# First quarter's B and C rows by DMA instead of TensorE, and the first MLP's weights loaded in fifteen parts

## The chip, the cores and the metric

The kernel runs on one core of a Trainium2 chip. The metric is the device time of one execution in microseconds (us). Before the change three runs gave 525.49, 527.42 and 527.47 us, a median of 527.42 us.

## The reference

Two layers follow each other. Each is a gated state-space block (Mamba style) driven by a context, and a gated MLP; x is (4, 256, 256), the context (4, 256, 128). Cut to what matters here:

```python
x = in_proj_w @ ctx                        # (256 channels, L) per batch element
u = silu(causal_conv4(x) + conv_b)
dt_lo, Bm, Cm = split(x_proj_w @ u)        # 8, 16 and 16 rows
delta = softplus(dt_proj_w @ dt_lo + dt_proj_b)
for t in range(L):                         # 16 states n per channel
    state = state * exp(delta[t] * A) + (delta[t] * u[t]) * Bm[t]
    y[t] = sum_n(state * Cm[t])
y = (y + D * u) * silu(z)                  # z from the normalised x; added to x with a tanh gate
```

The MLP of layer 0 is a mixture of experts: eight experts and a shared one, each 176 wide, all computed as one product 1584 wide, with the two best experts per token weighted by a router. The MLP of layer 1 is 2048 wide with packed 4-bit weights that are unpacked in the kernel. Both end in x + tanh(g) * mlp(norm(x)).

## The kernel before, in words

Tokens (1024) are cut into two halves of 512. Two layers by two halves make four quarters ph = 0 to 3 (the first quarter is ph 0). Channels (256) lie on 128 partitions in two groups j = 0, 1. Every engine walks through one list of steps, `ORDER` (L129 to L192), and does its own part of each: `i` is the input projection, `c` the convolution, `p` the projections to dt, B and C, `z` the layernorm, `s<n>.<j>` one state of the scan, `gate` the end of a block, `x` the layernorm and router ahead of an MLP, `up`, `tanh`, `mul`, `cb` and `down` one tile of an MLP, `post` its end. The list fixes the order in every engine's queue; semaphores do the rest.

State s (0 to 63, sixteen to a quarter) goes through four engines. ScalarE (ACT) makes dA = exp(delta * A) into a PSUM bank per j (L783). VectorE (DVE) makes dBu = du * B for both j (L1064), then one scan per j (L1071). GpSimd (POOL) multiplies by C into hC (L940). TensorE (PE) adds the hC up in PSUM by an identity matrix (L573). dA of the next state waits for the scan of this one.

B and C of a state are one row of 512 tokens each, which all 128 partitions need. In quarters 1 to 3 the 32 rows go to DRAM (`write_rows`, L413), and for each state SyncE (SP) issues two DMAs that read one row 128 times, into three rotating buffers Bs and Cs (`spread`, L418), two states ahead. In quarter 0 PE does it: `broadcast` (L544) multiplies by a column of a picking matrix, B into the PSUM banks DN, which dBu reads from there, C into a passing bank PB, which ACT copies to Cs (`copy_row`, L768). The rows for that are split into a high and a low part in `bc` (L760 on ACT, L1039 on DVE).

The first MLP's weights (`w_sb`, 4.7 MB in four DMAs, L407 to L411) are issued at the very start, ahead of the first chunk of packed weights (`load_chunk(0)`, L464). The first `up` waits for all of them (L646). SP issues all DMAs in order; a wait of SP holds all that is behind it.

The convolution of a quarter is eight matmuls with diagonal weights for each j, a Silu on ACT behind it (L743). Silu, Softplus and Exp each need their own table on ACT; a change of table is an ACT_TABLE_LOAD.

Of the kernel before, what the change touches and what calls it, by code (L numbers as in the profile page):

```python
# [25 lines left out]
P = 128  # L26
# [13 lines left out]
PH = 4  # L40
# [66 lines left out]
def fills(s):  # L107

    return len([q for q in range(DS, s + 1) if q % RBC == s % RBC])
# [14 lines left out]
def tile_of(fi):  # L124
# [47 lines left out]
up3.12 tanh3.12 mul3.12 gate3.0 gate3.1 split40
up3.13 tanh3.13 mul3.13 split41 gate3.2 gate3.3
up3.14 tanh3.14 mul3.14 split42 down3.12 down3.13 down3.14 x4.0 x4.1
up3.15 tanh3.15 mul3.15 split43
up4.0 tanh4.0 mul4.0 down3.15 post3.0 post3.1 split44 dsplit4.0
up4.1 tanh4.1 mul4.1 split45 down4.0 dsplit4.1
up4.2 tanh4.2 mul4.2 split46 dsplit4.2 down4.1
up4.3 tanh4.3 mul4.3 split47 down4.2 dsplit4.3
up4.4 down4.3 tanh4.4 mul4.4 split48 dsplit4.4  # L180
up4.5 tanh4.5 mul4.5 split49 dsplit4.5 down4.4
up4.6 tanh4.6 mul4.6 down4.5 split50 dsplit4.6
up4.7 tanh4.7 mul4.7 split51 down4.6 dsplit4.7
up4.8 down4.7 tanh4.8 mul4.8 split52 dsplit4.8
up4.9 down4.8 tanh4.9 mul4.9 split53 dsplit4.9
up4.10 tanh4.10 mul4.10 down4.9 split54 dsplit4.10
up4.11 tanh4.11 down4.10 mul4.11 split55 dsplit4.11
up4.12 tanh4.12 mul4.12 down4.11 split56 dsplit4.12
up4.13 down4.12 tanh4.13 mul4.13 split57 dsplit4.13
up4.14 tanh4.14 mul4.14 dsplit4.14 down4.13  # L190
up4.15 tanh4.15 mul4.15 down4.14 dsplit4.15 down4.15 post4.0 post4.1
# [37 lines left out]
def banks_of(order):  # L229
# [3 lines left out]
    for what, *at in order:  # L233
        if what == "lead" and at[0] == 0:
            keys += [(n, "C") for n in range(LEAD)]
        elif what == "gate" and at[1] == 2:
            keys += [(at[0], "gT", b) for b in range(HB)]
        elif what == "pre" and at[1] == 1:
            keys += [(at[0], "xT", hk) for hk in range(2)]
        elif what == "pre" and at[1] in (2, 4):  # L240
            keys.append((at[0], "logit" if at[1] == 2 else "c"))
        elif what == "scan" and at[1] == 0 and at[0] + LEAD < DS:
            keys.append((at[0] + LEAD, "C"))
# [12 lines left out]
def flamingo_kernel(nc, x, ctxT, inT, xpT, dtT, evec, gains, w1T, w3T, w2T, gwT, bias, pkG, pkU, pkD,  # L256
# [5 lines left out]
    with ctx:  # L262
# [48 lines left out]
        bc = low_high[:, 0:HT]  # L311
# [19 lines left out]
        with nc.sbuf_tensor("early", [P, 6, NJ, HT], F32) as early:  # L331
# [16 lines left out]
        pick_f = thf[:, 0:32]  # L348
# [25 lines left out]
        names = """consts_ready taps_ready xin_ready xs_ready xc_ready conv_done u_ready xd_ready hi_ready bc_ready  # L374
            dtr_ready ud_ready delta_ready du_ready b_cast c_cast c_copied dA_ready
# [17 lines left out]
        def _(sp):  # L393
# [5 lines left out]
            sp.dma_start(pick_f[:, :], iota32).then_inc(ld_p, 16)  # L399
# [7 lines left out]
            sp.dma_start(w13_sb[:, 0:2, :], w1T.rearrange("(k p) f -> p k f", p=P)).then_inc(ld_w, 16)  # L407
            sp.dma_start(w13_sb[:, 2:4, :], w3T.rearrange("(k p) f -> p k f", p=P)).then_inc(ld_w, 16)
            full = NF0 // P
            sp.dma_start(w2_sb[:, 0:full, :], w2T[0:full * P, :].rearrange("(t p) h -> p t h", p=P)).then_inc(ld_w, 16)  # L410
            sp.dma_start(w2_sb[0:NF0 - full * P, full, :], w2T[full * P:NF0, :]).then_inc(ld_w, 16)  # L411

            def write_rows(ph):  # L413

                sp.wait_ge(hi_ready, ph + 2)
# [71 lines left out]
            sp.wait_ge(rows_written, 16 * (PH - 1))  # L487
# [3 lines left out]
        def _(pe):  # L491
# [35 lines left out]
            def prep(ph, st):  # L527
                ly = ph // 2
                if st == 0:

                    xd = passing((ph, "x"), hi_ready, ph + 2)
# [5 lines left out]
                elif st == 1:  # L537
                    pe.wait_ge(hi_ready, ph + 2 if ph else 1)
# [4 lines left out]

            def broadcast(s):  # L544

                if s == 0:
                    pe.wait_ge(bc_ready, 1)
                    pe.wait_ge(pick_ready, 1)

                if s >= 2:  # L550
                    pe.wait_ge(dBu_ready, s - 1)
                nc.tensor.matmul(DN[s % 2][:, :], pick[BC0:P, s:s + 1].broadcast_to([P - BC0, P]), bc[BC0:P, :],  # L552
                                 start=True, stop=True).then_inc(b_cast, 1)
                nc.tensor.matmul(passing((s, "C"), c_copied, s + 1)[:, :],
                                 pick[BC0:P, DS + s:DS + s + 1].broadcast_to([P - BC0, P]), bc[BC0:P, :],
                                 start=True, stop=True).then_inc(c_cast, 1)
# [734 lines left out]
```

## Time and profile before

| | |
|---|---|
| profiled execution | 527.28 us, span 525.4 us |
| median of three runs | 527.42 us |
| PE | 483.4 us busy (92%) |
| DVE | 395.2 us (75%) |
| POOL | 298.9 us (57%) |
| ACT | 281.5 us (54%) |
| DMA | 45.98 MB, mean 88 GB/s |

The busy time of PE contains waiting between pipelined matmuls, as their ends are modelled. The times in the rows are in us from the start of the span. An fp32 matmul is recorded as two instructions.

### The profile page before, as it was taken

How to read it: one execution, taken by the hardware profiler on the slowest of the kernel's cores; microseconds unless marked ns; L12 is line 12 of the kernel's file. 1: busy time of each engine (PE TensorE's matmuls, PEld its weight loads, DVE VectorE, ACT ScalarE, POOL GpSimd, SP SyncE). 2: the span in 40 equal slices, each digit the busy share in tenths (PEclk: the TensorE clock that was granted, in tenths of full speed). 3: DMA queues.
4: the chain of work that ended last, by engine and by line, in shares of the span. 5: the costliest groups of instructions: out<-in, count | busy, mean ns of one | idle time of the engine just before them, and what ended most of it. 6: DMA issues, size and time to landing. Idle time of an engine off the chain costs nothing. (4 is left out here: it accounts for less than half of the span.)

```text
span 525.4 us, 4960 instructions
## 1 busy us (share of the span) xinstructions
PE 483.4 (92%) x1392; PEld 253.3 (48%) x1392; DVE 395.2 (75%) x505; ACT 281.5 (54%) x450; POOL 298.9 (57%) x267
## 2 busy tenths in 40 slices
PE   4869999639999999899999999799999998999995
PEld 2323444234434444344434444355655655788883
DVE  3568776788799898997997998897898964444442
ACT  3796868252346444343245623556789843555552
POOL 0135554572978667581766785675666763444540
PEclk9888999958999999999999999989999999999997
DMA  7900000312445444232544432132434300100001
GB/s 237 348 5 0 2 0 20 100 64 75 124 140 166 139 94 168 82 100 61 179 138 130 161 129 70 62 100 80 118 123 115 86 1 0 41 0 1 0 0 41
DMA packets 29098, 45.98 MB, mean 88 GB/s; under 512 B 4968, under 2 KB 10776, under 8 KB 29072
## 3 DMA queue, kind: packets, MB, share of 16 engines
q1 hardware_dynamic: 29072, 45.67, 28.2%
q8 instruction: 11, 0.18, 0.1%
q14 instruction: 15, 0.12, 0.1%
HBM read 44.38 MB, written 1.28 MB: 87 GB/s over the span
## 5 line engine op out<-in xcount | busy, mean ns | idle before, releaser
L940 POOL TENSOR_TENSOR hC<-hs,Cs 128x512 f32<-128x512 f32 x128 | 183.0, 1445 | 96.9 <-DVE hs L1071 71.6
L1071 DVE TENSOR_TENSOR_SCAN hs<-dA,dBu 128x512 f32<-128x512 f32 x128 | 151.4, 1213 | 19.7 <-ACT dA L783 14.1
L783 ACT ACTIVATE dA<-delta,nA 128x510 f32<-128x510 f32 x128 | 86.9, 687 | 85.1 <-DVE hs L1071 84.7
L573 PE MATMUL Y<-hC,id_sb 128*128 128x512 f32 x256 | 122.2, 604 | 2.2 <-POOL hC L940 2.0
L657 PE MATMUL PB<-xT,wr 128*128 128x512 f32 x384 | 99.6, 409 | 4.0 <-DVE thf L1160 2.5
L653 PE MATMUL PB<-early,w_sb 128*128 128x512 f32 (+1 forms) x208 | 96.5, 608 | 3.9 <-DVE thf L1160 2.1
L657 PEld LDWEIGHTS PB<-xT,wr 128*128 128x128 f32 x384 | 72.6, 191 | 26.8 <-issue 10.0
L690 PE MATMUL DN<-act_t,w_sb 128*128 128x512 f32 (+1 forms) x168 | 77.8, 595 | 0.6 <-POOL act_t L972 0.6
L573 PEld LDWEIGHTS Y<-hC,id_sb 128*128 128x128 f32 x256 | 47.2, 191 | 62.4 <-issue 53.0
L1064 DVE TENSOR_TENSOR dBu<-du,Bs 128x1024 f32<-128x1024 f32 x48 | 67.2, 1400 | 2.7 <-DMA Bs<-rows 2.6
L653 PEld LDWEIGHTS PB<-early,w_sb 128*128 128x128 f32 (+1 forms) x208 | 38.7, 190 | 55.4 <-issue 47.6
L952 POOL TENSOR_TENSOR wr<-wG,wr 128x256 fp32r<-128x256 f32 x32 | 27.7, 865 | 60.3 <-ACT wr L863 60.3
L972 POOL TENSOR_TENSOR act_t<-thf,cbs 128x512 f32<-128x512 f32 x22 | 37.4, 1698 | 26.1 <-DMA cbs<-rows 13.5
L690 PEld LDWEIGHTS DN<-act_t,w_sb 128*128 128x128 f32 (+1 forms) x168 | 31.4, 190 | 38.5 <-issue 35.2
L885 ACT ACTIVATE thf<-PB 128x512 f32<-128x512 f32 (+1 forms) x26 | 15.4, 593 | 50.8 <-PE PB L653 30.1
L1172 DVE TENSOR_TENSOR act_t<-thf,PB 128x512 f32<-128x512 f32 x32 | 21.9, 684 | 23.4 <-PE PB L657 15.6
L1150 DVE TENSOR_TENSOR low_high<-act_t,low_high 128x512 fp32r<-128x512 f32 x16 | 17.4, 1087 | 24.2 <-ACT low_high L872 24.1
L887 ACT ACTIVATE thf<-PB 128x512 f32<-128x512 f32 x32 | 19.2, 599 | 20.1 <-PE PB L657 19.9
L693 PE MATMUL DN<-low_high 128*128 128x512 f32 x96 | 24.8, 393 | 2.0 <-DVE low_high L1150 2.0
L1160 DVE SCALAR_TENSOR_TENSOR thf<-thf,PB 128x512 f32<-128x512 f32 (+1 forms) x26 | 17.5, 674 | 10.2 <-ACT thf L885 10.0
L783 ACT ACT_TABLE_LOAD x19 | 24.4, 1283 | 0.3
L1064 DVE TENSOR_TENSOR dBu<-du,DN 128x1024 f32<-128x1024 f32 x16 | 19.2, 1197 | 3.4 <-PE DN L552 3.4
(124 smaller groups left out, 476.4 us busy)
## 6 DMA issues: line engine op xcount, KB each, us to landing
Bs<-rows SPq DMA_DIRECT2D x48, 256.0 KB, 3.7
Cs<-rows SPq DMA_DIRECT2D x48, 256.0 KB, 4.1
cbs<-rows SPq DMA_DIRECT2D x8, 256.0 KB, 3.5
w_sb<-in_w1T SPq DMA_DIRECT2D x1, 1584.0 KB, 8.5
w_sb<-in_w3T SPq DMA_DIRECT2D x1, 1584.0 KB, 12.0
w_sb<-in_w2T SPq DMA_DIRECT2D x1, 1536.0 KB, 15.5
x_sb<-in_x SPq DMA_DIRECT2D x1, 1024.0 KB, 7.3
pk<-in_pkG SPq DMA_DIRECT2D x4, 256.0 KB, 2.5
```

What stands on the lines that cost most here:

```text
L573: nc.tensor.matmul(Y[j][:, :], id_sb[:, :], hC[:, j, s % RC, :], start=False, stop=(n == DS - 1)).then_inc(y_done[j], 1)
L653: mm = nc.tensor.matmul(bank[0:rows, :], w13_sb[:, 2 * which + hk, t * P:t * P + rows], xF[:, k % 2, hk, :], start=(hk == 0), stop=(hk == 1))
L657: mm = nc.tensor.matmul(bank[0:rows, :], wr[:, fi % RW, w, 2 * which + hk, 0:rows], xT[:, k % 2, v, hk, :], start=(hk == 0 and n == 0), st ...
L690: mm = nc.tensor.matmul(DN[hm][:, :], w, act_t[0:rows, fi % 2, :], start=(t == 0), stop=(t == last))
L693: mm = nc.tensor.matmul(DN[hm][:, :], vr[:, w, hm * P:(hm + 1) * P], a_parts[v], start=(t == 0 and n == 0), stop=(t == last and n == 2))
L783: nc.scalar.activation(dA[j][:, :].rearrange("p (b l) -> p b l", b=HB)[:, :, 1:L], delta[:, ph % 2, j, :].rearrange("p (b l) -> p b l", b= ...
L940: nc.gpsimd.tensor_tensor(hC[:, j, s % RC, :], hs[:, s % RH, j, :], Cs[:, s % RBC, :], ALU.mult).then_inc(hc_ready, 1)
L952: ins = nc.gpsimd.tensor_tensor(wr[:, fi % RW, 1, a, :], src, wr[:, fi % RW, 0, a, :].bitcast(F32), ALU.subtract)
L972: nc.gpsimd.tensor_tensor(act_t[:, fi % 2, :], thf[:, :], cbs[:, g % RG, :], ALU.mult).then_inc(act0_ready, 1)
L1064: nc.vector.tensor_tensor(dBu[:, s % RU, :, :], du[:, ph % 2, :, :], row.unsqueeze(1).broadcast_to([P, NJ, HT]), ALU.mult).then_inc(dBu_re ...
L1071: nc.vector.tensor_tensor_scan(hs[:, s % RH, j, :], dA[j][:, :], dBu[:, s % RU, j, :], 0.0, ALU.mult, ALU.add).then_inc(h_ready, 1)
L1172: nc.vector.tensor_tensor(act_t[:, fi % 2, :], thf[:, :], up3[:, :], ALU.mult).then_inc(act1_ready, 1)
```

## The change

- B and C of quarter 0 go through DRAM and `spread` like those of the other quarters. `broadcast`, `copy_row`, the picking matrix (its load, its cast), `bc` and the waits on them are taken out.
- The weights of the first MLP are loaded in fifteen parts, one behind the spread at each of the states 0 to 14: eight parts of 396 KB for w1 and w3, six of 256 KB and one of 48 KB for w2.
- `write_gates`, which writes to the DRAM rows of quarter 0, also waits until all row DMAs of quarter 0 have landed.
- `ORDER` is relaid. The sequence ahead of the first scan and the places of the steps among the states and the MLP tiles change; the set of steps is the same.

```diff
 def fills(s):
-    return len([q for q in range(DS, s + 1) if q % RBC == s % RBC])
+    return s // RBC + 1
...
-i0.0 i0.1 c0.0 c0.1 i1.0 i1.1 z0.0 p0.0 p0.1 z0.1 z0.2 c1.0 c1.1 p0.2 z0.3 lead0 p1.0 s0.0 s0.1 s1.0 p1.1 s1.1
-   s2.0 p1.2 s2.1 s3.0 s3.1 s4.0 s4.1 i2.0 s5.0 s5.1 c2.0 s6.0 s6.1 i2.1 s7.0 s7.1 c2.1 s8.0 s8.1 i3.0 s9.0 s9.1
+i0.0 i0.1 c0.0 c0.1 i1.0 i1.1 p0.0 z0.0 z0.1 z0.2 z0.3 c1.0 c1.1 p0.1 p0.2 lead0 p1.0 s0.0 s0.1 s1.0 p1.1 s1.1
+   s2.0 p1.2 s2.1 s3.0 s3.1 s4.0 i2.0 s4.1 s5.0 s5.1 c2.0 i2.1 s6.0 s6.1 s7.0 s7.1 c2.1 i3.0 s8.0 s8.1 s9.0 s9.1
    c3.0 i3.1 s10.0 s10.1 s11.0 s11.1 c3.1 s12.0 s12.1 s13.0 s13.1 s14.0 s14.1 s15.0 s15.1 gate0.0 gate0.1
-   gate0.2 gate0.3 lead1 s16.0 x1.0 s16.1 x1.1 s17.0 s17.1 x1.2 s18.0 x1.3
-up1.0 tanh1.0 mul1.0 x1.4 s18.1 cb1.0
-up1.1 tanh1.1 s19.0 down1.0 s19.1 z1.0 mul1.1 z1.1 cb1.1
+   gate0.2 gate0.3 lead1 s16.0 x1.0 s16.1 x1.1 s17.0 s17.1 s18.0 x1.2 x1.3
+up1.0 tanh1.0 mul1.0 x1.4 s18.1 s19.0 cb1.0
+up1.1 tanh1.1 s19.1 z1.0 z1.1 down1.0 z1.2 mul1.1 cb1.1
...
-            sp.dma_start(pick_f[:, :], iota32).then_inc(ld_p, 16)
...
-            sp.dma_start(w13_sb[:, 0:2, :], w1T.rearrange("(k p) f -> p k f", p=P)).then_inc(ld_w, 16)
-            sp.dma_start(w13_sb[:, 2:4, :], w3T.rearrange("(k p) f -> p k f", p=P)).then_inc(ld_w, 16)
-            full = NF0 // P
-            sp.dma_start(w2_sb[:, 0:full, :], w2T[0:full * P, :].rearrange("(t p) h -> p t h", p=P)).then_inc(ld_w, 16)
-            sp.dma_start(w2_sb[0:NF0 - full * P, full, :], w2T[full * P:NF0, :]).then_inc(ld_w, 16)
+            def load_weights(n):
+                full = NF0 // P
+                if n < 8:
+                    w, f = [w1T, w3T][n // 4], slice(n % 2 * NF0 // 2, (n % 2 + 1) * NF0 // 2)
+                    k = n // 2 % 2
+                    sp.dma_start(w13_sb[:, n // 2, f], w[k * P:(k + 1) * P, f]).then_inc(ld_w, 16)
+                elif n < 14:
+                    t = slice(2 * (n - 8), 2 * (n - 7))
+                    sp.dma_start(w2_sb[:, t, :], w2T[t.start * P:t.stop * P, :].rearrange("(t p) h -> p t h", p=P)).then_inc(ld_w, 16)
+                else:
+                    sp.dma_start(w2_sb[0:NF0 - full * P, full, :], w2T[full * P:NF0, :]).then_inc(ld_w, 16)
...
             def spread(s):
                 ph, n = divmod(s, DS)
                 if n == 0:
-                    sp.wait_ge(rows_written, 16 * ph)
-                sp.wait_ge(dBu_ready, s - RBC + 1)
+                    sp.wait_ge(rows_written, 16 * (ph + 1))
+                if s >= RBC:
+                    sp.wait_ge(dBu_ready, s - RBC + 1)
                 sp.dma_start(Bs[:, s % RBC, :], rows[ph, n:n + 1, :].broadcast_to([P, HT])).then_inc(b_filled[s % RBC], 16)
-                sp.wait_ge(hc_ready, 2 * (s - RBC) + 2)
+                if s >= RBC:
+                    sp.wait_ge(hc_ready, 2 * (s - RBC) + 2)
                 sp.dma_start(Cs[:, s % RBC, :], rows[ph, DS + n:DS + n + 1, :].broadcast_to([P, HT])).then_inc(c_filled[s % RBC], 16)
...
             for what, *at in order:
-                if what == "prep" and at[1] == 0 and at[0]:
+                if what == "prep" and at[1] == 0:
                     write_rows(at[0])
-                elif what == "scan" and at[1] == 0 and (ahead(at[0], LEAD) or 0) >= DS:
+                elif what == "scan" and at[1] == 0 and ahead(at[0], LEAD):
                     spread(at[0] + LEAD)
-                elif what == "lead" and at[0]:
+                if what == "scan" and at[1] == 0 and at[0] < 15:
+                    load_weights(at[0])
+                elif what == "lead":
                     for n in range(LEAD):
                         spread(at[0] * DS + n)
...
             def scan(s, j):
                 ph = s // DS
                 if j == 0:
-                    if ph == 0:
-                        dve.wait_ge(b_cast, s + 1)
-                        row = DN[s % 2][:, :]
-                    else:
-                        dve.wait_ge(b_filled[s % RBC], 16 * fills(s))
-                        row = Bs[:, s % RBC, :]
+                    dve.wait_ge(b_filled[s % RBC], 16 * fills(s))
+                    row = Bs[:, s % RBC, :]
```

## Rows read from the trace of the kernel before

**Rows 1.** Windows: stretch, length, then PE, PEld, DVE, ACT, POOL busy (instructions), clock, DMA.
```profile
124.00:375.00 251.00, 242.43 (x631) 111.66 (x630) 220.93 (x279) 116.00 (x178) 167.88 (x125) 0.99 0.39 118
450.00:520.00 70.00, 67.85 (x294) 53.92 (x293) 29.91 (x34) 36.36 (x79) 31.81 (x44) 0.99 0.02 8
```
**Rows 2.** Waits of DVE, 26 to 100 us: who waited, for whom; total, times, longest.
```profile
DVE hs L1071 <- ACT dA L783: 13.8, 6, 3.5
```
**Rows 3.** Timeline of DVE: start, duration, operation, count, idle time before it.
```profile
52.11 2.34 DVE L1071 TENSOR_TENSOR_SCAN hs<-dA,dBu 128x512 f32<-128x512 f32 x2
...
55.65 2.34 DVE L1071 TENSOR_TENSOR_SCAN hs<-dA,dBu 128x512 f32<-128x512 f32 x2
...
61.73 2.34 DVE L1071 TENSOR_TENSOR_SCAN hs<-dA,dBu 128x512 f32<-128x512 f32 x2 [2.63 <-ACT dA L783]
...
97.04 2.34 DVE L1071 TENSOR_TENSOR_SCAN hs<-dA,dBu 128x512 f32<-128x512 f32 x2
...
142.31 2.34 DVE L1071 TENSOR_TENSOR_SCAN hs<-dA,dBu 128x512 f32<-128x512 f32 x2
...
146.11 1.22 DVE L1071 TENSOR_TENSOR_SCAN hs<-dA,dBu 128x512 f32<-128x512 f32 x1
```
**Rows 4.** Timeline of ACT and DVE, 17 to 32 us.
```profile
17.76 0.60 ACT L758 ACTIVATE sp_q<-PB 128x512 f32<-128x512 f32 x1 [0.60 <-PE PB L534]
18.38 0.59 ACT L760 ACTIVATE low_high<-PB 64x512 fp32r<-64x512 f32 x1
...
23.52 1.28 ACT L743 ACT_TABLE_LOAD   x1
26.25 0.69 ACT L743 ACTIVATE u<-PB,ev 128x512 f32<-128x512 f32 x1 [1.44 <-PE PB L523]
...
28.30 1.07 ACT L773 ACTIVATE Cs<-PB 128x512 f32<-128x512 f32 x2
...
31.41 1.23 DVE L1071 TENSOR_TENSOR_SCAN hs<-dA,dBu 128x512 f32<-128x512 f32 x1 [3.52 <-ACT dA L783]
```
**Rows 5.** Timeline of ACT, 55 to 61 us, around the Silu of c2.0.
```profile
55.19 1.28 ACT L743 ACT_TABLE_LOAD   x1
58.44 0.69 ACT L743 ACTIVATE early<-PB,ev 128x512 f32<-128x512 f32 x1 [1.97 <-PE PB L523]
59.10 0.60 ACT L773 ACTIVATE Cs<-PB 128x512 f32<-128x512 f32 x1
59.71 1.28 ACT L783 ACT_TABLE_LOAD   x1
```
**Rows 6.** Line L1064, dBu: count, shortest, median and longest in ns.
```profile
L1064 DVE TENSOR_TENSOR dBu<-du,Bs x48: 1192/1381/2018, 106.9 to 422.6; 128x1024 f32<-128x1024 f32 x48
L1064 DVE TENSOR_TENSOR dBu<-du,DN x16: 1195/1196/1222, 26.7 to 95.8; 128x1024 f32<-128x1024 f32 x16
```
**Rows 7.** Timeline of PE: the first two tiles of `up`.
```profile
118.37 6.00 PE L653 MATMUL PB<-early,w_sb 128*128 128x512 f32 x8
...
128.08 3.60 PE L653 MATMUL PB<-early,w_sb 128*128 128x512 f32 x8
```
**Rows 8.** DMA: issue to landing of rows and Bs, SP's weight issue, two windows.
```profile
rows<-sp_q SPq DMA_DIRECT2D x3, 64.0 KB, 1.6
...
DMA to landing us min/median/max: 3.0/3.7/5.4
...
9.06 9.02 SPq L411 DMA_DIRECT2D w_sb<-in_w2T  x1
...
202.00:203.00 1.00, 1.00 (x3) 0.38 (x2) 0.00 (x0) 0.00 (x0) 0.94 (x1) 1.00 0.44 125
205.00:206.00 1.00, 1.00 (x3) 0.38 (x2) 1.00 (x2) 0.17 (x1) 0.00 (x0) 1.00 1.07 414
```
**Rows 9.** Windows of the scan in quarter 0, columns as in rows 1.
```profile
38.00:40.00 2.00, 2.00 (x4) 0.50 (x3) 1.64 (x2) 1.46 (x3) 0.95 (x2) 0.50 0.00 0
94.00:96.00 2.00, 1.33 (x3) 0.30 (x2) 2.00 (x3) 0.82 (x2) 1.29 (x2) 1.00 0.29 75
```

More of the change, by code:

```diff
@@ new lines @@
+up1.3 tanh1.3 s22.0 down1.2 s22.1 mul1.3 cb1.3
+up1.4 s23.0 tanh1.4 s23.1 s24.0 p2.0 mul1.4 cb1.4 s24.1 s25.0
+up1.5 tanh1.5 s25.1 s26.0 s26.1 p2.1 down1.3 mul1.5 cb1.5 down1.4 deq0
+up1.6 tanh1.6 s27.0 s27.1 mul1.6 cb1.6
+up1.7 tanh1.7 s28.0 s28.1 mul1.7 cb1.7 z1.3 down1.5 unpack1 p2.2
+up1.8 s29.0 tanh1.8 s29.1 s30.0 mul1.8 cb1.8 down1.6 down1.7 deq1
+up1.9 tanh1.9 down1.8 s30.1 mul1.9 cb1.9 s31.0
+up1.10 s31.1 gate1.0 lead2 s32.0 down1.9 s32.1 tanh1.10 s33.0 gate1.1 mul1.10 cb1.10 s33.1 gate1.2 gate1.3
@@ new lines @@
+up1.11 tanh1.11 x2.0 mul1.11 s34.0 down1.10 down1.11 s34.1 s35.0 s35.1 x2.1 s36.0 s36.1
+up1.12 tanh1.12 s37.0 mul1.12 x2.2 s37.1 x2.3
+up2.0 unpack2 tanh2.0 mul2.0 x2.4 cb2.0 down1.12 post1.0 s38.0 post1.1 s38.1 s39.0 s39.1
+up2.1 tanh2.1 down2.0 mul2.1 cb2.1
+up2.2 tanh2.2 down2.1 deq2 mul2.2 cb2.2
+up2.3 tanh2.3 s40.0 s40.1 mul2.3 z2.0 unpack4 cb2.3
+up2.4 tanh2.4 mul2.4 p3.0 down2.2 p3.1 down2.3 deq4 z2.1 s41.0 z2.2 cb2.4
+up2.5 tanh2.5 s41.1 s42.0 mul2.5 cb2.5
+up2.6 s42.1 tanh2.6 unpack3 s43.0 mul2.6 down2.4 down2.5 deq3 p3.2 cb2.6
@@ new lines @@
+up3.2 tanh3.2 down3.1 s55.0 unpack9 mul3.2 split30
+up3.3 tanh3.3 down3.2 deq9 mul3.3 split31
+up3.4 tanh3.4 s55.1 s56.0 down3.3 mul3.4 split32
+up3.5 tanh3.5 down3.4 unpack6 s56.1 z3.0 mul3.5 z3.1 deq6 z3.2 split33
+up3.6 tanh3.6 s57.0 unpack10 s57.1 s58.0 mul3.6 down3.5 split34
+up3.7 down3.6 deq10 tanh3.7 mul3.7 split35
+up3.8 z3.3 tanh3.8 s58.1 unpack7 s59.0 down3.7 mul3.8 deq7 split36
+up3.9 tanh3.9 s59.1 s60.0 down3.8 s60.1 mul3.9 split37
+up3.10 tanh3.10 unpack11 s61.0 mul3.10 down3.9 deq11 split38
@@ L179 @@
[L179 to L184, printed above, removed]
+up4.1 tanh4.1 down4.0 mul4.1 split45 dsplit4.1
+up4.2 tanh4.2 down4.1 mul4.2 split46 dsplit4.2
+up4.3 down4.2 tanh4.3 mul4.3 split47 dsplit4.3
+up4.4 tanh4.4 mul4.4 down4.3 split48 dsplit4.4
+up4.5 tanh4.5 mul4.5 down4.4 split49 dsplit4.5
@@ L233, in banks_of @@
     for what, *at in order:
-        if what == "lead" and at[0] == 0:
-            keys += [(n, "C") for n in range(LEAD)]
-        elif what == "gate" and at[1] == 2:
+        if what == "gate" and at[1] == 2:
             keys += [(at[0], "gT", b) for b in range(HB)]
@@ L430, in write_gates @@
                 sp.wait_ge(cT_ready, k)
+                for n in range(RBC):
+                    sp.wait_ge(b_filled[n], 16 * fills(DS - 1 - (DS - 1 - n) % RBC))
+                    sp.wait_ge(c_filled[n], 16 * fills(DS - 1 - (DS - 1 - n) % RBC))
                 sp.dma_start(rows[0, (k - 1) * E:k * E, :], cT[:, :]).then_inc(gates_written, 16)
@@ L537, in prep @@
                 elif st == 1:
-                    pe.wait_ge(hi_ready, ph + 2 if ph else 1)
+                    pe.wait_ge(hi_ready, ph + 1)
                     for j in range(NJ):
@@ L542, in prep @@
                                          start=True, stop=True).then_inc(dtr_ready, 1)
[L544 to L556, printed above, removed]
             def sum_state(s, j):
@@ L584, in scan @@
             def scan(s, j):
-                if j == 0 and s + LEAD < DS:
-                    broadcast(s + LEAD)
                 if j:
@@ L645, in up @@
                 if fi == 0:
[L646 removed]
+                    pe.wait_ge(ld_w, 16 * 15)
                 if k > 2:
@@ L706, in post @@
                     mm.then_inc(oTT_ready, 1)
-            def lead(ph):
-                if ph == 0:
-                    for s in range(LEAD):
-                        broadcast(s)
-            work = {"inp": inp, "conv": conv, "prep": prep, "lead": lead, "scan": scan, "gate": gate, "pre": pre, "up": up,
+            work = {"inp": inp, "conv": conv, "prep": prep, "scan": scan, "gate": gate, "pre": pre, "up": up,
                     "down": down, "post": post}
@@ L788, in lead @@
                     act.wait_ge(consts_ready, 1)
-                    for s in range(LEAD):
-                        copy_row(s)
                 for j in range(NJ):
@@ L795, in scan @@
                 ph, n = divmod(s, DS)
-                if j == 0 and s + LEAD < DS:
-                    copy_row(s + LEAD)
                 if ahead(s, 1):
@@ L1011, in _ @@
                     nc.vector.tensor_scalar(nA[:, :, :, :], nA[:, :, :, :], -1.0, None, ALU.mult).then_inc(consts_ready, 1)
-            nc.vector.tensor_copy(pick[:, :], pick_f[:, :]).then_inc(pick_ready, 1)
             dve.wait_ge(tg_ready, 1)
@@ L1034, in prep @@
             def prep(ph, st):
-                if st == 1 and ph == 0:
-                    dve.wait_ge(hi_ready, 2)
-                    low = bc[96:P, :]
-                    nc.vector.tensor_tensor(low, sp_q[96:P, :], low.bitcast(F32), ALU.subtract).then_inc(bc_ready, 1)
-                elif st == 2 and ph == 0:
-                    dve.wait_ge(bc_ready, 1)
+                if st == 2 and ph == 0:
                     for j in range(NJ):
```

110 lines of the change are left out of this document (32 added, 78 removed).

## The prediction, made before the change was run

> **What bounds the kernel now.** I read the table by stretches first [rows 1]. From 124 us to the end TensorE (PE) is busy in 242 of 251 us, then 67.9 of 70. Its busy time includes waiting between pipelined matmuls, but it hardly ever stands still, so behind the first up tile the order of PE's work sets the end, and whatever brings that tile forward brings the end forward by as much. That is my first choice: I price only what lies ahead of the first up tile, which starts at 118.37 us [rows 7], and treat the rest as shifted.
>
> Ahead of it lies the first quarter's scan: 16 states, each on VectorE (DVE) a dBu and two scans. The timeline of DVE shows two paces [rows 3]: undisturbed, one state takes 55.65 - 52.11 = 3.54 us, and that is DVE back to back. Where ScalarE (ACT) is late with dA, the gap is longer, as at 61.73 after 2.63 us of waiting. The waits of DVE up to 100 us say how much this is in all [rows 2]: 13.8 us in six waits for dA, the longest of 3.5 us being the first scan's, so about 10.3 us in the other five. The scan starts at 31.41 us [rows 4], its last pair at 97.04 us [rows 3]. From there a serial chain of 21 us (gate, layernorm, transposes) leads to the first up; it keeps its steps.
>
> So the quarter is a DVE line with holes that ACT makes, and ACT's holes come from table loads and from PE.
>
> **The start.** Before the first scan ACT now spends 0.59 us on the copy into bc (L760), 1.28 us on the table load at 23.52, 1.44 us waiting for the second half-conv and 1.07 us on two Cs copies [rows 4], 4.4 us in all. The copies go with the broadcasts. The load goes because z0.3 (a Silu) now stands while Silu's table is still loaded, and p0.1's Softplus follows both Silus. The wait goes because p0.1's dt matmuls no longer stand ahead of that conv on PE, which now starts right behind p0.0. Against this, dBu of state 0 still needs du, made behind the second delta; I estimate that it ends 0.4 us later than ACT alone would allow. Sum: **-4.0 us**, first scan at about 27.4.
>
> What replaces the broadcast must be there by then. The rows are written when sp_q is, at 17.76 + 0.60 = 18.36 us [rows 4]. The write lands 1.6 us after its issue, a Bs row 3.7 us (3.0 to 5.4) after its own [rows 8], so with some 0.8 us of issuing B of state 0 is there at about 24.5 (26.2 at the worst), and du only at about 26.1. Cover: 1.6 us; at the worst 0.1 us is lost. This needs SP to be free at 18.36. Now it is held 9.02 us at the last weight load (L411) [rows 8], and chunk 0's nine loads come after that. With the weights out of the way these are issued from about 7.5 us on, and SP waits in write_rows(0) with only the spreads behind it. In the same queue the new write_rows(0..1) stand ahead of spread(2): SP sits there until ACT has copied sp_q for quarter 1, just behind the two first dA, about 28.7; B of state 2 then lands at about 33, wanted at 33.6. Tight, but at 5.4 us only 1.2 us are lost.
>
> **The pace.** dBu reads its row from SBUF and no longer from PSUM. A quarter-1 stretch with nothing else on DVE has 146.11 - 142.31 = 3.79 us per state [rows 3], against 3.54: **+0.25 x 15 = +3.75 us**. Between bounds of 0 (a dBu that meets no GpSimd work) and 0.8 (the longest dBu from SBUF took 2.02 us against a constant 1.20 from PSUM, [rows 6]) per state I take this one, as it is the same loop undisturbed. GpSimd's two hC of a state lie inside that same loop, so it stays off the path. The Trainium skill's GPSIMD Engine Reference, Specifications, says that GpSimd shares its SBUF interfaces with VectorE and contends with instructions that have two SBUF inputs; that speaks against moving the row to SBUF, and the trace agrees, with 1.20 us for every dBu from PSUM and up to 2.02 us from SBUF [rows 6].
>
> **The holes.** Four half-convs of quarters 2 and 3 (counted from 0) lie in this scan. At the first, ACT leaves dA at 55.19 for a table load, waits 1.97 us for PE, does the Silu, copies a Cs row and loads the table back, until 60.99: 5.8 us [rows 5]. Without the copy (0.60) and the PE wait that is 3.2 us, with the xin copy that the new order puts beside it about 3.85. DVE can go without ACT for 3.79 + 1.45 (one state and the next dBu) less two dA of 0.69, about 3.85. So a hole closes if PE has the conv ready. PE loses two broadcast matmuls per state, but the conv still stands behind a state's sums, which wait for hC; by my count of the new order two of the four convs come about 1.1 us late and two don't. The rest of the 10.3 us, at quarter 1's Softplus, closes, as ACT has no rows to copy there. So 2.2 us of 10.3 stay: **-8.1 us**. Bounds: -10.3 (all close) and 0 (all stay).
>
> **At no cost.** The 32 broadcast matmuls, 16 Cs copies, the pick cast and load, and bc's subtraction are in the terms above or beside other work. Each state adds SP one or two row issues and a weight issue, under 0.6 us each; SP has 3.79 us. B of state s+3 is issued about 8 us before dBu wants it, C likewise, against 5.4 us for the longest landing [rows 8]. The weights go out behind states 0 to 14, the last at about 84 us, and the first up tile wants them at about 110. write_gates' new waits on the row semaphores are met 20 us before they are reached. The relaid order behind the first up changes no PE work; it can win at most PE's idle time there, 8.6 + 2.2 us [rows 1], and could lose as much. I take 0, plus or minus 3.
>
> **Sum.** -4.0 - 8.1 + 3.75 = -8.35 us. The profiled execution took 527.28 us (a span of 525.4 and 1.9 around it), 0.14 below the median of 527.42; 527.28 - 8.35 = **518.9 us**.
>
> **Rivals.**
> 1. The rows come too late, because 256 KB for B, 256 for C and 396 for weights share one queue per state. They need 908 KB / 3.79 us = 240 GB/s; below that rate the queue sets the pace of the first eight states. Against it: Bs and Cs rows queued back to back moved at 414 GB/s [rows 8]. For it: three microseconds earlier, with other transfers in the queue, it was 125 GB/s [rows 8], at which a state takes 7.3 us: 8 x 3.5 = 28 us more than forecast, **547 us**. Chance 0.06. The Trainium skill's DMA: Bandwidth & Descriptors (Rules for kernel authors) asks for 1 MiB or more per DMA, which the split weights no longer are, and its Bandwidth table gives 138 GB/s for 64 KB; at that rate a state would take 6.6 us and the time would be an estimated 541 us. The row of 414 GB/s, from transfers of 256 KB, speaks against that rule here.
> 2. PE's clock. PE has less to do in the quarter. At 38 to 40 us, behind the lull around the first scan, it was granted 1.2 GHz, though busy for 2.00 of 2 us; at 94 to 96 us it kept 2.4 GHz with 1.33 of 2 us [rows 9]. The new load looks like the latter. If the clock is low at all four convs, each takes 6.00 instead of 3.60 us (eight matmuls of 512 columns at either level, [rows 7]): 9.6 us back, **528.5 us**, no change. Chance 0.07.
> 3. The new order loses behind the first up what the quarter won: a gain of under 2.6 us is left (chance 0.08, about 526), or a loss beyond that (0.05, about 531).
> 4. The start is not won, as rows or SP are late there: 518.9 + 4.0 = **522.9 us**; with some holes left, up to 524.7. Chance 0.13.
> 5. All holes close and the order saves PE's idle time too: below 516. Chance 0.06.
>
> **Chances and range.** The forecast, 516 to 522, has 0.55. What a measurement of this kernel can tell from no change is about 0.5%, 2.6 us. Faster by more: 0.55 + 0.13 + 0.06 = 0.74; within: 0.07 + 0.08 = 0.15; slower: 0.06 + 0.05 = 0.11. From 514 to 527 lie the forecast, rival 4 and most of 3's first half and of 5, about 0.8.
>
> **What will show it.** The first scan at about 27.4 us; undisturbed states 3.79 us apart; DVE's waits for dA in the quarter about 2 us and none for Bs; last pair at about 88.7; first up at about 110, and from there to the end about as long as now. Wrong if Bs or Cs appear among the waits, if PE's clock stays at half past 45 us, or if the stretch behind the first up changes its length by over 3 us.

## The result and the profile after

The changed kernel took **512.72 us** (median of four runs, 510.98 to 516.05) against 526.88 beside it: a ratio of 0.9719 [0.9687, 0.9750]. Run twice more unchanged, each time beside the kernel before on one chip, it gave 0.9741 [0.9714, 0.9768] (514.85 us) and 0.9749 [0.9723, 0.9775] (514.17 us). So the gain is some 14 us where 8.35 was forecast, and the time lies below the range. The profiled execution took 516.05 us (span 514.3), the longest of its four. The times in the table are each from one profiled execution.

| us from the start | before | after | again (experiment 1) | again (experiment 7) |
|---|---|---|---|---|
| first scan starts | 31.41 | 27.93 | 27.38 | 27.07 |
| last pair of the quarter starts | 97.04 | 87.31 | 86.03 | 85.74 |
| first up starts | 118.37 | 108.66 | 107.38 | 107.08 |
| from there to the end of the span | 407.0 | 405.6 | 405.7 | 401.9 |

The waits of DVE from 20 to 100 us, kernel after (who waited, for whom: total, times, longest):

```profile
DVE du L1002 <- ACT delta L744: 5.0, 1, 5.0
DVE xn L1051 <- PE Y L566: 2.0, 2, 1.6
DVE x_sb L1059 <- PE PB L593: 0.9, 1, 0.9
DVE dBu L1018 <- DMA Bs<-rows: 0.4, 1, 0.4
```

The 13.8 us of waiting for dA [rows 2] are gone: ACT's dA is not in the list. A row from DRAM was late once, by 0.4 us. In the two repeats of this kernel it is the other way round: no row is late, and one wait for dA of 0.4 us is there, behind quarter 1's Softplus. The timeline of DVE, kernel after (start, duration, operation, count, idle time before it), at the start of the scan and in an undisturbed part:

```profile
25.20 1.29 DVE L1002 TENSOR_TENSOR du<-u,delta 128x512 f32<-128x512 f32 x2 [5.02 <-ACT delta L744]
26.60 1.23 DVE L1018 TENSOR_TENSOR dBu<-du,Bs 128x1024 f32<-128x1024 f32 x1
27.93 2.34 DVE L1025 TENSOR_TENSOR_SCAN hs<-dA,dBu 128x512 f32<-128x512 f32 x2
...
34.47 2.21 DVE L1018 TENSOR_TENSOR dBu<-du,Bs 128x1024 f32<-128x1024 f32 x1 [0.39 <-DMA Bs<-rows]
...
45.24 2.34 DVE L1025 TENSOR_TENSOR_SCAN hs<-dA,dBu 128x512 f32<-128x512 f32 x2
47.50 1.45 DVE L1018 TENSOR_TENSOR dBu<-du,Bs 128x1024 f32<-128x1024 f32 x1
49.04 1.22 DVE L1025 TENSOR_TENSOR_SCAN hs<-dA,dBu 128x512 f32<-128x512 f32 x1
```

ACT ahead of the first scan, in the same kernel:

```profile
21.98 0.67 ACT L726 ACTIVATE u<-PB,ev 128x512 f32<-128x512 f32 x1
...
23.18 1.28 ACT L744 ACT_TABLE_LOAD   x1
```

The second half-conv's Silu waits for nobody any more and needs no table load of its own [rows 4]; the next load is Softplus's. The first scan follows du, not the row, and state follows state at 49.04 - 45.24 = 3.80 us, against 3.54 before [rows 3]. Where quarter 2's first half-conv (the convolution of one j) goes through ACT, which took 5.8 us before [rows 5], the timeline of ACT now reads:

```profile
52.12 1.28 ACT L726 ACT_TABLE_LOAD   x1
53.41 0.69 ACT L726 ACTIVATE early<-PB,ev 128x512 f32<-128x512 f32 x1
54.00 0.59 ACT L717 ACTIVATE xin<-PB 128x512 f32<-128x512 f32 x1
54.61 1.28 ACT L755 ACT_TABLE_LOAD   x1
55.90 1.30 ACT L755 ACTIVATE dA<-delta,nA 128x510 f32<-128x510 f32 x2
```

That is 55.90 - 52.12 = 3.78 us, and DVE does not notice. No bracket stands behind the Silu: PE had the half-conv ready, as its own timeline shows (kernel after):

```profile
46.33 1.12 PE L566 MATMUL Y<-hC,id_sb 128*128 128x512 f32 x2 [1.07 <-POOL hC L905]
47.85 1.10 PE L526 MATMUL PB<-xin,wU 128*128 128x512 f32 x2 [0.40 <-ACT xin L717]
48.78 2.72 PE L530 MATMUL PB<-xin,wU 128*128 128x510 f32 x6
```

The sums in the first line still wait, 1.07 us for hC, but the conv behind them ends at 51.50, before ACT starts its table load. Two windows of the kernel after (stretch, length, PE, PEld, DVE, ACT, POOL busy, granted clock, DMA share, GB/s):

```profile
30.00:45.00 15.00, 12.63 (x24) 4.43 (x22) 14.33 (x12) 9.94 (x14) 11.63 (x8) 0.89 0.63 222
45.00:90.00 45.00, 38.34 (x86) 15.28 (x85) 43.58 (x36) 30.70 (x40) 40.79 (x25) 1.00 0.68 220
```

From 45 to 90 us DVE is busy in 43.58 of 45 us, and PE had its full clock of 2.4 GHz. DMA moved 220 GB/s there. A stretch as long, and about as far behind the first up, as that of [rows 1], in the same columns:

```profile
114.40:365.40 251.00, 244.54 (x635) 112.42 (x633) 223.89 (x281) 119.48 (x183) 164.05 (x126) 0.99 0.39 119
```

PE is busy for 2.1 us more of it than before (242.43), at the same clock.

### The profile page after: what moved, and what is told of

Read it like the earlier page. It is cut to its first block and busy times, and to the rows that moved or that the text cites. A ratio compares the mean times of both kernels' runs of the same rounds, so it can differ in the third digit from the quotient of the medians.

```text
span 514.3 us, 4913 instructions
## 1 busy us (share of the span) xinstructions
PE 471.9 (92%) x1360; PEld 248.6 (48%) x1360; DVE 399.4 (78%) x503; ACT 274.6 (53%) x435; POOL 308.9 (60%) x267
## 5 line engine op out<-in xcount | busy, mean ns | idle before, releaser
L905 POOL TENSOR_TENSOR hC<-hs,Cs 128x512 f32<-128x512 f32 x128 | 197.7, 1559 | 77.2 <-DVE hs L1025 38.3
L644 PE MATMUL PB<-early,w_sb 128*128 128x512 f32 (+1 forms) x208 | 98.2, 617 | 3.5 <-DVE xT L1069 1.9
L648 PE MATMUL PB<-xT,wr 128*128 128x512 f32 x384 | 98.5, 405 | 2.2 <-DVE xT L1069 1.0
L1018 DVE TENSOR_TENSOR dBu<-du,Bs 128x1024 f32<-128x1024 f32 x64 | 91.8, 1435 | 1.8 <-DMA Bs<-rows 1.6
L648 PEld LDWEIGHTS PB<-xT,wr 128*128 128x128 f32 x384 | 71.5, 188 | 24.7 <-issue 7.3
L937 POOL TENSOR_TENSOR act_t<-thf,cbs 128x512 f32<-128x512 f32 x22 | 35.3, 1604 | 29.0 <-DMA cbs<-rows 12.1
L853 ACT ACTIVATE thf<-PB 128x512 f32<-128x512 f32 (+1 forms) x26 | 15.4, 593 | 47.7 <-PE PB L644 34.3
L681 PEld LDWEIGHTS DN<-low_high 128*128 128x128 f32 x96 | 18.2, 191 | 6.5 <-POOL low_high L924 2.7
```

The costliest lines, as they stand in the source:

```text
L644: mm = nc.tensor.matmul(bank[0:rows, :], w13_sb[:, 2 * which + hk, t * P:t * P + rows], xF[:, k % 2, hk, :], start=(hk == 0), stop=(hk == 1))
L648: mm = nc.tensor.matmul(bank[0:rows, :], wr[:, fi % RW, w, 2 * which + hk, 0:rows], xT[:, k % 2, v, hk, :], start=(hk == 0 and n == 0), st ...
L681: mm = nc.tensor.matmul(DN[hm][:, :], vr[:, w, hm * P:(hm + 1) * P], a_parts[v], start=(t == 0 and n == 0), stop=(t == last and n == 2))
L905: nc.gpsimd.tensor_tensor(hC[:, j, s % RC, :], hs[:, s % RH, j, :], Cs[:, s % RBC, :], ALU.mult).then_inc(hc_ready, 1)
L937: nc.gpsimd.tensor_tensor(act_t[:, fi % 2, :], thf[:, :], cbs[:, g % RG, :], ALU.mult).then_inc(act0_ready, 1)
L1018: nc.vector.tensor_tensor(dBu[:, s % RU, :, :], du[:, ph % 2, :, :], row.unsqueeze(1).broadcast_to([P, NJ, HT]), ALU.mult).then_inc(dBu_re ...
```

## The experiments

Each kernel is the changed one with one edit, unless it says otherwise; ratios are against the kernel before on the same chip.

**1. The same again, and one half of the order put back at a time.** The first run is the changed kernel unchanged.

> The changed kernel once more, nothing altered. Its profiled execution took 516.05 us while its other executions took 511 to 514, so the profile shows a gain of 9.7 us ahead of the first up tile (118.37 to 108.66) and 1.4 behind it, and 3.3 us of the median's gain of 14.2 have no place yet. Theory A (the executions differ behind the first up tile): this profile has the first up at 108 to 109 us again, and the stretch behind it is shorter than 405.6 us by whatever this execution is faster than 516. Theory B (they differ ahead of it): the first up moves by 2 us or more. Both expect 511 to 516 us.

Measured: 514.85 us, 0.9741 [0.9714, 0.9768]; its profile fills the fourth column of the table above. That execution took 515.45 us: the first up came 1.3 us sooner than in the first profile, and the stretch behind it was as long. So this run settles neither theory. Experiment 7's execution took 510.79 us, and 3.8 us of the difference lie behind the first up.

In the next, `ORDER` behind `gate0.1` (its tail) is that of the kernel before.

```diff
-   gate0.2 gate0.3 lead1 s16.0 x1.0 s16.1 x1.1 s17.0 s17.1 s18.0 x1.2 x1.3
+   gate0.2 gate0.3 lead1 s16.0 x1.0 s16.1 x1.1 s17.0 s17.1 x1.2 s18.0 x1.3
...
```

> The changed kernel with the order of before behind gate0.1 (gate, layernorm and all of both MLPs); rows by DMA, split weights and the relaid first quarter stay. Theory A (the relaid order behind the first up is worth the missing 3 to 5 us): first up still at about 108.7, total 516 to 518 us. Theory B (it is worth 1 us or nothing, as PE has no idle time to give): 512 to 514 us.

Measured: 516.35 us, 0.9766 [0.9739, 0.9792], 1.5 us more than the run above, with intervals that overlap. The timing alone doesn't separate them, the trace does. Waits of PE in that kernel, from the first up to the end:

```profile
PE PB L648 <- DVE thf L1114: 2.5, 1, 2.5
PE PB L644 <- DVE thf L1114: 2.1, 2, 1.2
...
PE PB L648 <- ACT thf L855: 1.6, 1, 1.6
```

and in the unchanged run:

```profile
PE DN L681 <- DVE low_high L1104: 2.0, 1, 2.0
PE PB L644 <- DVE xT L1069: 1.9, 1, 1.9
PE PB L644 <- DVE x_sb L1059: 1.6, 2, 1.1
```

The first two waits, for `mul` to free an up tile's banks, are 4.6 us in the old order and are not in the new one's list; the wait for xT of 1.9 us has come in their place. In sum PE stands still behind the first up for 407.03 - 390.12 = 16.9 us in the kernel before, and for 17.1 with its tail put back; with the new tail it is 14.3 (the profile after), 14.3, 15.0 and 15.4 us (experiments 1, 7 and 2). In all eleven profiles with the new tail it is 14.3 to 15.4 us, 14.9 on average. The relaid tail wins about 2 us.

Next, `ORDER` up to `gate0.1` (its head) is that of the kernel before; rows come by DMA.

```diff
-i0.0 i0.1 c0.0 c0.1 i1.0 i1.1 p0.0 z0.0 z0.1 z0.2 z0.3 c1.0 c1.1 p0.1 p0.2 lead0 ...
+i0.0 i0.1 c0.0 c0.1 i1.0 i1.1 z0.0 p0.0 p0.1 z0.1 z0.2 c1.0 c1.1 p0.2 z0.3 lead0 ...
```

> The changed kernel with the order of before up to gate0.1, so with z0.3 behind the second conv, p0.1 ahead of it, and each xin copy a state away from its Silu; rows by DMA and split weights stay. Theory A (the DMA rows close the holes, and the order only saves the table load and the wait at the start): first scan at about 30 us instead of 27.9, DVE's waits for dA at the four half-convs under 1 us each, total 514 to 517. Theory B (the order of the convs closes the holes): waits of 1 to 2.5 us at the half-convs again, total 519 to 523.

Measured: 518.35 us, 0.9793 [0.9758, 0.9829]. Waits of DVE from 20 to 100 us:

```profile
DVE hs L1025 <- ACT dA L755: 4.7, 3, 3.7
...
DVE dBu L1018 <- DMA Bs<-rows: 1.8, 1, 1.8
```

3.7 of the 4.7 us are the first scan's, which starts at 29.93 us; 1.0 us is left for the whole quarter behind it. So the old order has next to no holes once the rows come by DMA, as theory A had it, though the time lies between the two theories' ranges. Of the 4 us won at the start the DMA alone brings 1.5 (31.41 to 29.93), the new head the other 2.5 (to 27.38, experiment 1). That split is rough, as it compares single executions: in the eight profiles with the same new head and no weights in front the first scan starts anywhere from 26.73 to 29.45 us.

**2. The order alone.** The kernel before, with the changed kernel's `ORDER`: TensorE still broadcasts, and the weights still go out in front.

```diff
-i0.0 i0.1 c0.0 c0.1 i1.0 i1.1 z0.0 p0.0 p0.1 z0.1 z0.2 c1.0 c1.1 p0.2 z0.3 lead0 ...
+i0.0 i0.1 c0.0 c0.1 i1.0 i1.1 p0.0 z0.0 z0.1 z0.2 z0.3 c1.0 c1.1 p0.1 p0.2 lead0 ...
...
```

> The kernel of before with the changed kernel's whole order: rows by TensorE, Cs copies on ACT and the four weight loads in front stay. Theory A (the DMA rows carry most of the gain): the start wins 1 to 3 us, the holes at the half-convs stay at 1.5 to 3 us each, states stay 3.54 us apart, total 518 to 524 us. Theory B (the order carries most of it): 512 to 516 us.

Measured: 523.56 us, 0.9904 [0.9879, 0.9930], so a gain of 5 us. Wait of DVE for dA, 20 to 100 us:

```profile
DVE hs L1071 <- ACT dA L783: 11.3, 5, 3.2
```

The first scan starts at 31.10 us, having waited 1.64, and 9.7 us of holes are still there. The run before this one has the old order and next to no holes, and experiment 4 has the weights in front and a wait for dA of 0.4 us. So the holes belong to the broadcasts. The first up comes at 117.54 us, only 0.8 sooner than before, and the stretch behind it is 404.8 us long against 407.0: most of what the order alone wins in this profile is won by its tail.

**3. Which part of the broadcast.** A broadcast puts a copy on ACT, and a link from dBu over PE to that copy. Here each of the first fourteen states gets one ACT copy (0.60 us) that waits for nothing new, beside all its other work:

```diff
+                if j == 0 and s + LEAD < DS:
+                    if s >= 3:
+                        act.wait_ge(copied, s - 2)
+                    nc.scalar.activation(low_high[:, ...], in_sb[...], ACT.Copy).then_inc(copied, 1)
```

> The changed kernel with one copy of 128 x 512 on ACT added per state in quarter 0 (14, into a buffer nobody reads), as long as the Cs copies that were taken out, waiting for nobody. Theory A (ACT's own time makes the holes): each of the four half-convs and the Softplus shows a wait of DVE for dA of about 0.6 us, total 2 to 3 us above the changed kernel. Theory B (the copies cost only by waiting for TensorE): no waits for dA over 0.3 us, total the same.

And here the copy reads what two extra matmuls of 256 columns leave in PSUM, which PE starts when dBu of the state is done:

```diff
+                if j == 0 and s + LEAD < DS:
+                    pe.wait_ge(dBu_ready, s + 1)
+                    if s >= 2:
+                        pe.wait_ge(copied, s - 1)
+                    for n in range(2):
+                        mm = nc.tensor.matmul(DN[s % 2][:, n * DI:(n + 1) * DI], id_sb[:, :], in_sb[:, 0, :], ...)
+                    mm.then_inc(cast, 1)
...
+                    act.wait_ge(cast, s + 1)
...
+                    nc.scalar.activation(low_high[:, ...], DN[s % 2][:, :], ACT.Copy).then_inc(copied, 1)
```

> The changed kernel with the old coupling put back without its data: per state in quarter 0 two dummy matmuls of 256 columns on TensorE that wait for dBu, and a copy of their result on ACT that waits for them, ahead of dA. Theory A (the chain dBu to TensorE to ACT made the holes): waits for dA of 1.5 to 3 us at the half-convs, total 6 to 10 us above the changed kernel. Theory B (only ACT's time counts): like the run with the copy alone, 2 to 3 us above it.

Measured: 514.99 us, 0.9755 [0.9724, 0.9787], for the copy alone, which is no change against the kernel after; 522.53 us, 0.9902 [0.9879, 0.9926], with the link. DVE's wait for dA, first the copy alone:

```profile
DVE hs L1031 <- ACT dA L756: 2.2, 4, 0.6
```

then with the link:

```profile
DVE hs L1039 <- ACT dA L763: 8.4, 5, 3.1
```

The copy by itself brings 0.6 us at three of the four half-convs (the fourth wait of the list, 0.4 us, is the one at the Softplus that the repeats have without the copy): the prediction's count of 3.85 us of ACT's work against 3.85 that DVE can do without it leaves nothing to spare for 0.60 more. From the first scan to the first up its profile takes 81.6 us against 80.0 in the repeats; the measured times don't tell that apart, where theory A had 2 to 3 us. The link brings the holes back, 8.4 us of waiting, and nearly 8 us of time with them (0.9755 to 0.9902). ACT's waits for the half-convs, 40 to 100 us, say where. In the kernel before:

```profile
ACT early L743 <- PE PB L523: 3.7, 2, 2.0
...
ACT u L743 <- PE PB L523: 2.7, 2, 1.8
```

and with the link:

```profile
ACT early L734 <- PE PB L531: 2.6, 2, 1.9
ACT u L734 <- PE PB L531: 1.4, 2, 0.7
```

With the copy alone, as in the kernel after, no such wait is in the list. So about half of the 8.4 us, 4.0, is PE's half-conv coming late, behind matmuls that wait for dBu; most of the rest is the copy, which stands behind the Silu in ACT's queue and ahead of the dA that DVE needs next. Whether the matmuls' wait or their own work makes PE late (two of 256 columns take about 1.1 us in the trace) no run separates.

**4. Where the weights go.** The four whole loads of the kernel before, issued in front:

```diff
+            sp.dma_start(w13_sb[:, 0:2, :], w1T.rearrange("(k p) f -> p k f", p=P)).then_inc(ld_w, 16)
+            sp.dma_start(w13_sb[:, 2:4, :], w3T.rearrange("(k p) f -> p k f", p=P)).then_inc(ld_w, 16)
...
-                if what == "scan" and at[1] == 0 and at[0] < 15:
-                    load_weights(at[0])
```

> The changed kernel with the first MLP's weights in four loads ahead of everything else of the queue, as before; rows by DMA and order stay. Theory A (the parts had to leave the start, because SP is held there and the rows of state 0 come after it): SP is held about 9 us at the fourth load, the rows of quarter 0 are written at 22 us or later, the first scan starts at 30 to 32 instead of 27.9, and the total is 2 to 4 us above the changed kernel. Theory B (the transfers are hidden anyway): first scan within 0.5 us of 27.9, total the same.

Measured: 519.16 us, 0.9839 [0.9802, 0.9877]. Issues of SP in that kernel:

```profile
8.24 9.70 SPq L402 DMA_DIRECT2D w_sb<-in_w2T  x1
...
22.16 0.42 SPq L420 DMA_DIRECT2D rows<-sp_q  x1
27.78 0.35 SPq L429 DMA_DIRECT2D Bs<-rows  x1
```

and DVE's first dBu:

```profile
31.51 1.23 DVE L1020 TENSOR_TENSOR dBu<-du,Bs 128x1024 f32<-128x1024 f32 x1 [5.65 <-DMA Bs<-rows]
```

SP is held 9.70 us at a load, as before [rows 8], and the rows, issued 3 us late, need 5.6 us until the spread behind them may go (1.6 us from issue to landing before [rows 8]). dBu waits 5.65 us. Moving the weights back is worth some 5 us of the 14 (0.9839 against 0.974): without it the change still wins, but a good third less.

Then the same four loads at states 0 to 3 instead of fifteen at 0 to 14:

```diff
             def load_weights(n):
+                if n == 0:
+                    sp.dma_start(w13_sb[:, 0:2, :], w1T.rearrange("(k p) f -> p k f", p=P)).then_inc(ld_w, 16)
...
+                return
```

> The changed kernel with the weights in the four large loads of before (three of 1.5 MB, one of 48 KB), issued behind the spreads of states 0 to 3 instead of in fifteen parts. Theory A (the rows of B and C queue behind whatever is ahead of them, so large loads hold them up): Bs rows land 6 to 10 us after their issue at states 3 to 6, DVE waits for Bs 2 to 8 us in all, total 2 to 8 us above the changed kernel. Theory B (the rows are issued early enough, about 8 us ahead): waits for Bs under 0.5 us, total the same.

Measured: 520.80 us, 0.9874 [0.9845, 0.9902], 6.6 us over the same chip's run of the kernel after (514.17). DVE's wait for rows, 20 to 100 us, in that kernel:

```profile
DVE dBu L1029 <- DMA Bs<-rows: 5.7, 3, 2.7
```

one issue of SP:

```profile
37.68 8.02 SPq L436 DMA_DIRECT2D Bs<-rows  x1
```

and the landing of all rows of B:

```profile
DMA to landing us min/median/max: 3.0/3.7/15.7
```

The issue of a row behind the third of the large loads holds SP for 8.02 us, and the slowest row lands 15.7 us after its issue. In the kernel after the slowest took 6.7:

```profile
DMA to landing us min/median/max: 3.0/3.8/6.7
```

**5. The sums on PE.** The prediction left 2.2 us of holes because the half-conv would stand behind sums that wait for hC. This kernel makes that true: in the first quarter the sums come one state closer.

```diff
-                    sum_to(s - LAG + 1)
+                    sum_to(s - (1 if s < DS else LAG) + 1)
```

> The changed kernel with TensorE's sums in quarter 0 one state closer behind the scan (the sums of the state just before, which wait for its hC, stand ahead of a half-conv; now it is the state two before). The prediction counted the convs as standing there. Theory A (a conv that stands behind the latest sums is late for ACT): waits for dA of about 1 us at two or more of the four half-convs, total 1 to 4 us above the changed kernel. Theory B (the place of the sums doesn't matter): no waits over 0.5 us, total the same.

Measured: 517.99 us, 0.9814 [0.9788, 0.9840]. Wait of DVE for dA:

```profile
DVE hs L1025 <- ACT dA L755: 3.8, 4, 1.7
```

and the Silu of that first half-conv on ACT:

```profile
55.51 0.69 ACT L726 ACTIVATE early<-PB,ev 128x512 f32<-128x512 f32 x1 [1.30 <-PE PB L530]
```

1.30 us late for PE; at one more of the four it is 1.2, at the other two ACT does not wait. The holes are 3.8 us in four places, of which 0.4 at the Softplus stands in the repeats of the kernel after too. This kernel takes 3.8 us longer (514.17 on that chip), but its profile has 2.4 of them ahead of the scan, which starts at 29.45 us: the first loads land 1.0 us later there than in the last run of the kernel after, and the first convolution's matmuls take longer, why is open. No state's sums stand there, so the time is not the price of the holes alone; the waits are what the count was about.

**6. A shorter start.** Since du ends the start, this order puts `p0.1`, `p0.2` and `s0` ahead of `c1`, and moves `c1`, `z0.2`, `z0.3` and `p1` between the states.

```diff
-i0.0 i0.1 c0.0 c0.1 i1.0 i1.1 p0.0 z0.0 z0.1 z0.2 z0.3 c1.0 c1.1 p0.1 p0.2 lead0 p1.0 s0.0 s0.1 ...
+i0.0 i0.1 c0.0 c0.1 i1.0 i1.1 p0.0 z0.0 z0.1 p0.1 p0.2 lead0 s0.0 s0.1 c1.0 c1.1 s1.0 s1.1 ...
```

> The changed kernel with another order ahead of gate0.1: Softplus of quarter 0 right behind its sp_q copy, quarter 1's half-convs and projections, the normalise (z0.2) and its Silu (z0.3) moved in among the states. ACT then reaches dA about 3 us sooner, and the first scan waits for the row of B (landing at about 24.5 us). Theory A (ACT visits to other tables cost nothing as long as they fit into 3.85 us): first scan at about 26, DVE's waits for dA in the quarter under 1.5 us, total 0.5 to 2 us under the changed kernel. Theory B (each added table change opens a hole): holes of 1 us or more at the moved steps, total 1 to 3 us above it.

Measured: 514.62 us, 0.9749 [0.9710, 0.9787], no different from the kernel after (514.17 on that chip). DVE there:

```profile
23.98 1.23 DVE L1018 TENSOR_TENSOR dBu<-du,Bs 128x1024 f32<-128x1024 f32 x1 [2.10 <-DMA Bs<-rows]
25.31 2.34 DVE L1025 TENSOR_TENSOR_SCAN hs<-dA,dBu 128x512 f32<-128x512 f32 x2
27.56 3.39 DVE L992 SCALAR_TENSOR_TENSOR early<-early,ev 128x510 f32<-128x510 f32 x3
...
87.17 2.34 DVE L1025 TENSOR_TENSOR_SCAN hs<-dA,dBu 128x512 f32<-128x512 f32 x2 [0.21 <-ACT dA L755]
```

The scan starts 1.8 us earlier than in the last run of the kernel after, now bound by the row, and its last pair 1.4 us later: what DVE did before the scan (3.39 us of a conv) it now does in it. In a stretch that DVE bounds, moved work has to be work of another engine.

**7. Two controls.** The kernel before, and the kernel after once more, each unchanged.

> The kernel of before once more, nothing altered, for a second profile. The executions of both kernels scatter by some 3 us. Theory A (the scatter lies at the start, in when the first loads land and the first rows arrive): the stretch behind the first up tile is 407 us again, and the first up moves from 118.4 us by what this execution differs from 527.3. Theory B: the stretch behind the first up differs by 1 us or more. Both expect 526 to 530 us.

> The changed kernel once more, nothing altered, beside the other runs of this call, as the reference for differences of 1 to 2 us. Expected 512 to 516 us, first up at 107 to 109 us and 403.5 to 405.7 us behind it; the theories tried in this call do not differ on it.

Measured: 0.9999 [0.9981, 1.0018] and 0.9749 [0.9723, 0.9775]. The former's profile has the same 13.8 us of waits for dA as [rows 2], with the first up at 118.91 us and 406.3 us behind it.

## Why the prediction was off

**The start: right.** -4.0 us forecast; 31.41 to 27.93, 27.38 and 27.07 is -4.0 on average (-3.8 if the eight profiles of experiment 1's remark are set against the two of the kernel before). As forecast, the table load and ACT's wait are gone, and du and not the row is last; the cover was short at state 2 in one of the three, by 0.39 us.

**The pace: right.** 3.79 us forecast, 3.80 measured. dBu went to 1.45 us where it was 1.20 from PSUM [rows 6], and the price read off a later quarter was a good one. The rule on shared interfaces that the prediction took from the Trainium skill (GPSIMD Engine Reference, Specifications) fits: the first dBu of the kernel after, ahead of any hC, took 1.23 us from SBUF too, those beside GpSimd 1.45.

**The holes: cause right, count wrong.** That the broadcasts made them is what experiments 1 to 3 show. The step "by my count of the new order two of the four convs come about 1.1 us late" failed. I had read `sum_to(s - LAG + 1)`, with LAG = 2, one state too close: the sums ahead of a half-conv are those of an earlier state. PE still waits for their hC, but the conv is done in time, 1.9 us before ACT has its table in the place shown above (51.50 against 53.41). The kernel of experiment 5 has the waits I counted, 1.3 and 1.2 us at two of the four; the kernel after has none. The four holes at the half-convs, 9.9 of the 10.3 us, closed in all three profiles. The fifth, 0.4 us at quarter 1's Softplus, which I had closing, stays in the two repeats. So 8.1 us were forecast and 9.9 to 10.3 measured: about 2 us missed.

**The order behind the first up: wrong.** "I take 0, plus or minus 3" was a gain of about 2 us in PE's idle time (16.9 to 14.9, experiment 1). I had named that idle time as all there was to win, had counted it at 10.8 us in two stretches where it is 16.9 to the end, and read no list of what PE waits for in it, where 4.6 us stand at `mul`.

**The sum.** In the profiles the head gained 118.64 - 107.71 = 10.9 us (means of two executions before and three after; 8.35 forecast) and the rest 2.2 (406.7 to 404.4 us; 0 forecast), about 13 together, of the 14 us measured. The two missed terms, some 2 us each, are about 4 of the some 5.7 us that are lacking; the rest is not assigned. What happened is the fifth rival, "all holes close and the order saves PE's idle time too", at which I had put 0.06.

**The other rivals.** Rows too late: in the kernel after 0.4 us of waiting, with DMA at 220 GB/s over 45 us, so a queue that keeps up. With the weights in four loads behind the states the rival's mechanism is there, at 6.6 us and not 28. Fifteen parts of at most 396 KB beat four loads of which three are 1.5 MB, since other rows wait in the same queue. The Trainium skill's 1 MiB or more per DMA (DMA: Bandwidth & Descriptors, Rules for kernel authors) is its advice for the highest bandwidth; what counted here was when the next row landed. PE's clock: 1.00 from 45 to 90 us, no rival. Its price had been read too low: the tile of 6.00 us [rows 7] ran at a mean granted clock of 0.61, not at half throughout. The start not won: in part only where the order of before (experiment 1) or the weights in front (experiment 4) brought it back.

## What to carry to other kernels

In a loop that runs over several engines, look for the work that ties two of them together besides the loop itself: here matmuls that waited for one engine and held up another, with a copy at their end, cost 7.5 us more than the copy alone, which opened 1.8 us of waits and moved the time by nothing that these runs can tell. Before counting such a wait, write out for one step which instance of which operand stands ahead of it in each queue; an index that is one off changes the answer from none late to two of four. And when an order is relaid, read the list of waits of the engine that bounds the stretch before taking it at zero.

## What I had not expected of the hardware

The same program gets a different clock in the same stretch. Windows of the unchanged kernel in experiment 1, from 90, 210 and 216 us behind its first up (columns as above):

```profile
197.38:227.38 30.00, 28.22 (x84) 13.07 (x84) 27.77 (x43) 11.44 (x20) 17.90 (x15) 0.94 0.27 80
317.38:323.38 6.00, 4.08 (x12) 1.47 (x11) 4.64 (x6) 3.39 (x8) 4.40 (x5) 0.80 0.34 89
323.38:329.38 6.00, 6.00 (x14) 2.23 (x13) 4.16 (x5) 2.85 (x6) 5.64 (x5) 0.92 0.27 91
```

and the same stretches in experiment 7's:

```profile
197.08:227.08 30.00, 27.99 (x88) 12.82 (x86) 28.07 (x44) 12.31 (x21) 18.18 (x15) 1.00 0.22 79
317.08:323.08 6.00, 4.17 (x10) 1.27 (x11) 4.82 (x6) 3.81 (x9) 4.40 (x5) 1.00 0.26 86
323.08:329.08 6.00, 6.00 (x16) 2.66 (x15) 5.82 (x6) 2.68 (x6) 5.64 (x5) 1.00 0.26 91
```

Behind the first up these two executions differ by 405.7 - 401.9 = 3.8 us, with PE busy for 391.4 against 386.9 us and nearly the same waits. The clock goes with that difference, and not in these two alone. In the eleven profiles with the new tail the clock falls, besides the first few us, near 110, 210 and 395 us behind the first up: at all three in two of the longest (405.6 and 405.7 us), at none in the two shortest (401.2 and 401.9), at the last two in the other seven (403.6 to 405.6). What sets it apart in two executions of one program wasn't tried. So one execution here is good to some 4 us, and the kernel's tail had to be judged by PE's waits and not by one time.
